# A two-column sigmoid ahead of the expert loop of an attention and mixture-of-experts kernel

## The edit

One instruction is added to ScalarE's list, right ahead of the expert loop: a sigmoid of 128x2 numbers. It writes over the first two columns of bias_t, which nothing reads any more by then, and increments a semaphore that nothing waits for after that. No table load is written in the program; the compiler places them.

```diff
         neg_half = sb("neg_half", [P, CT])
+        tgain_spare = bias_t[:, 0:2]
         expert_ids = sb("expert_ids", [P, CT, EXPERTS])
...
             for n in range(6, 8):
                 late_parts(n)
 
+            nc.scalar.activation(tgain_spare, neg_half[:, 0:2], ACT.Sigmoid).then_inc(table_fetched, 1)
+
             def high_part(i, s):
 
                 act.wait_ge(xs_turned, i + 1)
```

## The program it belongs to

```python
x = x + jnp.tanh(g_xattn[0]) * _L0_xattn_ref(_layernorm(x, axis=-1), ctx_1024, ctx_1024, ...)
x = x + jnp.tanh(g_ffn[0]) * _L0_ffn_ref(_layernorm(x, axis=-1), ...)
...
    for e in range(E):
        h = jnp.einsum('btd,hd->bth', x, W1[e]) + b1[e]
        a, b = jnp.split(h, 2, axis=-1)
        g = a * jax.nn.sigmoid(b)
        eo = jnp.einsum('bth,dh->btd', g, Wo) + bo
        out = out + eo * comb[..., e:e + 1]
```

## Baseline

| what | value |
| --- | --- |
| median of 3 runs | 399.65 us (399.47 to 402.52) |
| the profiled execution's own time | 402.52 us |
| its span in the profile | 400.8 us |
| TensorE busy (PE) | 329.3 us, 82% |
| VectorE busy (DVE) | 257.0 us, 64% |
| ScalarE busy (ACT) | 184.8 us, 46% |
| GpSimd busy (POOL) | 121.3 us, 30% |
| the expert loop's copies (line 754), first and last start | 206.3 and 342.3 us |

### One profiled run, no edit

The page is one execution under the profiler, slowest core; times in us unless marked ns, Lnnn a source line. Parts: engine busy times, 40 slices in busy tenths (PEclk is TensorE's granted clock), DMA queues, the critical chain, the costliest instruction groups (busy, mean ns, idle before and its releaser), DMA issues.

```text
span 400.8 us, 6826 instructions
## 1 busy us (share of the span) xinstructions
PE 329.3 (82%) x1637; PEld 251.6 (63%) x1638; DVE 257.0 (64%) x699; ACT 184.8 (46%) x290; POOL 121.3 (30%) x141
## 2 busy tenths in 40 slices
PE   2977998989897998956339998989889898539996
PEld 2546776667675877946326776667666666437775
DVE  3177476583676367487805777777777777736663
ACT  3446574374345334223215666575765657212221
POOL 4256053134017503457700232332323333400000
PEclk9999998998998697776558999999999999959999
DMA  5780030030004103169964332332333223076882
GB/s 160 210 260 2 1 106 0 2 105 2 1 0 159 40 15 105 53 225 273 286 178 111 118 103 101 110 118 87 118 111 119 90 86 116 15 261 196 253 257 82
DMA packets 30860, 46.43 MB, mean 116 GB/s; under 512 B 3563, under 2 KB 23415, under 8 KB 30840
## 3 DMA queue, kind: packets, MB, share of 16 engines
q1 hardware_dynamic: 24640, 32.09, 27.1%
q0 software_dynamic: 4656, 12.66, 8.3%
q10 hardware_dynamic: 1544, 1.45, 1.2%
HBM read 30.37 MB, written 17.65 MB: 120 GB/s over the span
## 4 chain that ended last, share of the span: by engine, by line
PE 28%; DVE 24%; issue 17%; DMA 14%; ACT 6%; DVEq 6%; SPq 3%; POOL 1%; ACTq 1%; POOLq 0%
PE ps L1292 6%; PE ps L1322 5%; DMA w_rows<-routed_g 4%; DVE sig L1093 4%; DVEq L1087 4%; PE ps L1350 3%; PE ps L1306 3%; PE ps L1277 3%; DMA w_rows<-in_L_ffn_b 2%; PE ps L1525 2%; DMA x_all<-in_x 2%; ACT xs_hi L754 2%; PE ps L1249 2%; DVE xm L819 2%; DVE row_max L827 2%
## 5 line engine op out<-in xcount | busy, mean ns | idle before, releaser
L1487 PE MATMUL ps<-w_parts,xs_hi 128*128 x312 | 102.7, 422 | 13.0 <-DVE xs_lo L1073 12.9
L1487 PEld LDWEIGHTS ps<-w_parts,xs_hi 128*128 128x128 f32 x312 | 54.8, 192 | 34.0 <-issue 26.6
L1487 PE MATMUL ps<-w_parts,xs_lo 128*128 x156 | 49.6, 400 | 0.0
L758 ACT ACTIVATE sig<-sig 128x512 f32<-128x512 f32 x39 | 24.7, 633 | 48.0 <-DVE sig L1093 48.0
L572 POOL DMA_INDIRECT routed_g<-qo_t,return_id x20 | 21.2, 1060 | 64.1 <-DVE return_id L1105 64.1
L1093 DVE TENSOR_TENSOR sig<-ps,w_rows 128x512 f32<-128x512 f32 x39 | 27.0, 692 | 19.6 <-issue 16.9
L1487 PEld LDWEIGHTS ps<-w_parts,xs_lo 128*128 128x128 f32 x156 | 29.9, 191 | 6.5
L572 POOL DMA_INDIRECT routed_g<-k_blk,return_id x19 | 20.0, 1053 | 45.4 <-DVE return_id L1105 45.1
L827 DVE TENSOR_REDUCE row_max<-ps 128x8 f32<-128x512 f32 x32 | 21.9, 686 | 17.2 <-PE ps L1292 17.1
L1073 DVE TENSOR_TENSOR xs_lo<-ps,xs_hi 128x256 fp32r<-128x256 f32 x39 | 16.4, 421 | 24.4 <-ACT xs_hi L754 24.4
L518 POOL TENSOR_TENSOR w_parts<-work_lo,w_parts 128x512 fp32r<-128x512 f32 x16 | 20.9, 1307 | 36.1 <-ACT work_lo L645 36.0
(11 more groups left out here) (185 smaller groups left out, 642.3 us busy)
## 6 DMA issues: line engine op xcount, KB each, us to landing
w_rows<-in_L_ffn_W SPq DMA_DIRECT2D x8, 1024.0 KB, 6.5
w_rows<-routed_g SPq DMA_DIRECT2D x16, 512.0 KB, 4.6
bo_wide<-routed_x SPq DMA_DIRECT2D x20, 130.0 KB, 2.2
v_blk<-routed_x SPq DMA_DIRECT2D x19, 130.0 KB
x_all<-in_x SPq DMA_DIRECT2D x4, 512.0 KB, 8.4
b_linear<-in_L_ffn_b SPq DMA_DIRECT2D x4, 512.0 KB, 5.6
w_rows<-in_L_ffn_b SPq DMA_DIRECT2D x1, 2048.0 KB, 9.9
out<-qo_t SPq DMA_DIRECT2D x16, 128.0 KB, 2.7
```

The costliest lines, as they stand in the source:

```text
L758: nc.scalar.activation(sig[:, s], sig[:, s], ACT.Sigmoid).then_inc(sig_ready, 1)
L1487: last = nc.tensor.matmul(bank, xpart[:, s, d], wpart[:, bass.ds(e, 1), d, w].rearrange("p o n -> p (o n)"), start=(k == 0 and d == 0), st ...
```

## Forecast, written ahead of the run

The prediction took TensorE as nearest to a bound in the expert loop, busy 25.30 of 28 us. Taking 19 pairs x 0.65 us = 12.4 us off, with the new load free, it forecast 387.2 us, range 384.5 to 391.0.

## Measured

Run time went down by 3.2%.

| | before | after |
| --- | --- | --- |
| median of 4 runs each | 400.1 us (399.47 to 402.52) | 387.59 us (386.94 to 389.46) |
| span of the profiled execution | 400.8 us | 385.2 us |
| ScalarE busy | 184.8 us | 137.8 us |
| table loads of ScalarE | 39 | 2 |
| first and last copy into xs_hi | 206.3, 342.3: 136.0 us | 205.1, 327.1: 122.0 us |

The ratio is 0.9684, with a 95% interval of 0.963 to 0.974: 12.5 us less, by the interval 10.4 to 14.8. The two profiled executions differ by 15.6 us, as the one of the kernel before was the slowest of its four (402.52) and that of the changed kernel the fastest of its four (386.94); 14.0 of them lie between the first and the last copy into xs_hi, that is in the expert loop.

The account below looks back on a forecast made before the run.

Parts of the forecast that it names:

- Both loads leave the loop and one stands ahead of it: Expert loop: the 19 loads at the copy into xs_hi and 19 at the sigmoid go, 48.8 us of ScalarE work.
- The load at the sigmoid is hidden: At the loop's sigmoid: the load ends 0.54 us before the sigmoid starts, waiting for VectorE, so removing it is worth nothing.
- The load ahead of the loop costs nothing: Before the expert loop: the new load of 1.283 us should fall into waiting time.
- A pair gains the 0.65 us that TensorE waits for xs_lo, and no more: At the copy into xs_hi: xs_lo can begin at most 0.68 us sooner; TensorE has only 0.65 us idle to give.
- Times 19 pairs: Expert loop: the 0.65 us gain counted for 19 pairs of token tiles, 12.4 us.
- the sum of 12.4 us: Whole expert loop: total expected gain, 19 pairs x 0.65 us.

Follow-up runs that it names:

- a fill: Changed kernel plus, ahead of each turn's first copy into xs_hi, two ScalarE copies of unused PSUM banks onto themselves: 394.71 us; with one ahead of every copy, 391.35 us.

## Looking back

### Why the prediction was right in time, and which of its steps was off

The forecast was 387.2 us and 387.59 was measured. Main cause of the outcome: the table load at the copy into xs_hi stood in the path from one tile to the next. With that load alone put back, once in each of the loop's 19 turns (a turn takes a pair of tiles), the kernel took 402.46 us beside 402.78 for the kernel before, while twice as many loads at the sigmoids left it at 389.1.

- *Both loads leave the loop and one stands ahead of it.* So it was: 38 loads gone, one at the tiny sigmoid. A kernel with only that load ahead of the loop, and no tiny sigmoid, took 388.29 us.
- *The load at the sigmoid is hidden.* Right: with 38 loads there ScalarE's busy time rose by 48.2 us, to 186.0, and the time was 389.1, 0.8 us over the kernel with no load in the loop beside it.
- *The load ahead of the loop costs nothing.* Right: it ran from 197.32 us, and ScalarE waited until 205.10 for the first transposes. The rows named for this step gave the load's size, not this wait; in the kernel before it was 7.58 us.
- *A pair gains the 0.65 us that TensorE waits for xs_lo, and no more.* This term of the sum was too small: a pair went from 7.07 to 6.30 us, 0.77. TensorE's idle time is not all that the load cost. Before, the pair was set by a ring of ScalarE and VectorE (copy, VectorE's list up to the gate's bias, sigmoid, next copy) of 2.88 us a tile and 1.283 for the load, 2 x 2.88 + 1.283 = 7.04; after, by TensorE's 6.29. The gap in TensorE's row shows the smaller 0.65, because a group of matmuls starts before the last one's record has ended. In the kernel before:

```profile
275.04 0.62 PE L1487 MATMUL ps<-w_parts,xs_lo 128*128 x2
...
275.51 0.63 PE L1487 MATMUL ps<-w_parts,xs_hi 128*128 x2
```

Without a wait the next group starts 0.47 us after the one before (275.04 to 275.51); across the wait for xs_lo it was 1.28 (275.51 to 276.79), 0.81 lost, near the 0.77 that a pair gained. The lost overlap is booked as busy time: before, 25.30 us for 28.0 / 7.07 = 3.96 pairs, 6.39 a pair; after, 27.86 for 4.44 pairs, 6.27.

- *Times 19 pairs.* One too many: the first turn gained nothing, as its first three copies lie 9.22 us apart before and 9.24 after. The granted clock stood at 0.50 of full speed (1.2 GHz) from 206 to 211 us in both, and ScalarE waited for TensorE's transposes ahead of the second copy, 2.70 us before and 4.00 after. That leaves 18 pairs x 0.77 = 13.9 us, and the traces show 14.0 between the first and the last copy.

So the sum of 12.4 us lay close to the 12.5 of the medians, while the loop itself gained about 14; the interval of the times, 10.4 to 14.8 us, holds both. That close a meeting is partly luck: the term was too small and was counted once too often, and the kernel before, timed three times over, had medians of 400.1, 402.78 and 403.28 us. Beside the second of these, the kernel with the load alone ahead of the loop gained 402.78 - 388.29 = 14.5 us.

### What to carry to other kernels

Look at where a table load stands, not at how much of an engine's time all loads take: here those ahead of a sigmoid that waits longer than the load anyway were free, and those between two steps of a ring from tile to tile were paid in every turn, but for what TensorE's longer pair hid. To price the removal, add up each ring's steps for one turn and take the longest before and after. The idle gap of the busiest engine understated it here (0.65 us against 0.77); the distance of its starts across the gap came closer (0.81). Where a loop mixes a function with copies, one load ahead of it, by hand or by a tiny activation, can let one table serve every turn.

### What the runs showed that was not expected

- A load costs its own 1.283 us in the ring, and hardly more or less: a half of the pair went from 2.90 to 4.16 us with one, and the copy began 1.29 us after the load's start (277.30 to 278.59). The Trainium skill gives on the page ScalarE: Activation LUTs (What ACT_TABLE_LOAD costs) about 1283 ns and 1380 ns of drain, 2.66 us for a switch to another set. The trace agrees with the first figure and shows no second one between a load and its activation: not at the copies of the kernel before, and not where the changed kernel goes from the table of the earlier functions to the sigmoid's (load at 197.32, tiny sigmoid at 198.61); the measurement decides.
- Loading a table that is already there costs as much as any other load: the loads by hand in the loop, all of the sigmoid's own table, took 1283 ns each.
- Plain activations in a row overlap: a fill of 580 ns added only 0.51 us to the next one's start, and two of them 0.92 us to the path. A load started after the sigmoid's end in every row seen here (276.64 + 0.63 us, then 277.30).
